# Second tile's attention inside the first output projection of a transformer block, and an earlier load of x

### What is the reference?

```python
mod = silu(c) @ W_mod + b_mod
sh_msa, sc_msa, g_msa, sh_mlp, sc_mlp, g_mlp = split(mod, 6)
x = x + g_msa * attention(layernorm(x) * (1 + sc_msa) + sh_msa, W_qkv, W_out, b_out)
h = layernorm(x) * (1 + sc_mlp) + sh_mlp
x = x + g_mlp * (gelu(h @ W1 + b1) @ W2 + b2)      # gelu exact; attention: softmax(q k^T / 8) v per head
```

### What does the change do?

Bank order: `qk5` moves between `o0` and `o1` in `UNITS`. TensorE in a loop step: `attend(0)` moves behind `ff2(0)`, `attend(1)` between the two halves of `project_out(0)`, and `project_qk(5)` ahead of `project_out(1)`; in step 0 only `project_qk(5)` moves. VectorE: the biases of `ff2(0)` and of the first projection are added in the matching places, and in step 0 the layer norm and the turning of step 2's x come before the last weights are split. GpSimd's root for it moves with them, and the load of that x goes ahead of the last weight loads.

```diff
--- before.py
+++ after.py
@@ -30,7 +30,7 @@
 
 
 UNITS = ["v0", "ln2t", "v1", "v2", "v3", "ff1_0", "ff1_1", "ff1_2", "ff1_3", "qk0", "qk1", "qk2", "qk3", "qk4",
-         "ff2_0", "ff2_1", "o0", "o1", "qk5", "qk6", "qk7"]
+         "ff2_0", "ff2_1", "o0", "qk5", "o1", "qk6", "qk7"]
 BANK = {unit: i % 3 for i, unit in enumerate(UNITS)}
 BANK["ln1t"] = 1
 
@@ -327,9 +327,9 @@
             sp.wait_ge(stored, 16)
             load_res(0, Turn(1, 0))
             load_gate(gate2, 1, 0, gate2_in)
+            load_x(2, Turn(3, 2))
             for i in range(6, SMALL):
                 load_small(i)
-            load_x(2, Turn(3, 2))
             sort_features(1, 64)
             load_x(3, Turn(4, 3))
 
@@ -514,9 +514,10 @@
                 pe.wait_ge(w_hi_made, parts)
                 pe.wait_ge(w_lo_made, parts)
 
-            def left_by_step(this):
-
-                for u in range(5, 8):
+            def left_by_step(prev, this):
+
+                drained[BANK["o1"]] = (o_biased[1], prev.made)
+                for u in range(6, 8):
                     drained[BANK[f"qk{u}"]] = (qk_made[u], this.made)
 
             def first_step():
@@ -546,14 +547,15 @@
                 split(OUT_PARTS)
                 project_out(0, this)
                 attend(1, this)
+                project_qk(5, nxt)
                 project_out(1, this)
-                for u in range(5, 8):
+                for u in range(6, 8):
                     project_qk(u, nxt)
 
             def step(s):
                 prev, this, nxt = turns(pe, s)
                 sent = pe.snap(s * 64)
-                left_by_step(this)
+                left_by_step(prev, this)
                 values(0, this)
                 scores(0, this)
                 rows2_transposed(prev)
@@ -565,18 +567,20 @@
                     ff1(u, prev)
                 for u in range(5):
                     project_qk(u, nxt)
+                ff2(0, prev)
                 attend(0, this, sent)
-                ff2(0, prev)
                 ff2(1, prev)
-                project_out(0, this)
+                project_out(0, this, pairs=range(0, HP))
                 attend(1, this, sent)
+                project_out(0, this, pairs=range(HP, PAIRS))
+                project_qk(5, nxt)
                 project_out(1, this)
-                for u in range(5, 8):
+                for u in range(6, 8):
                     project_qk(u, nxt)
 
             def last_step():
                 prev, this, _ = turns(pe, STEPS - 1)
-                left_by_step(this)
+                left_by_step(prev, this)
                 values(0, this)
                 scores(0, this)
                 rows2_transposed(prev)
@@ -1000,22 +1004,22 @@
                 att_low(0, 0, this)
                 split_low(V_PARTS + 7)
                 att_low(0, 1, this)
-                for i in range(8, 10):
-                    split_low(V_PARTS + i)
+                split_low(V_PARTS + 8)
+                far = far_turn(dve, 0)
+                ln1_stats(far, 48)
+                split_low(V_PARTS + 9)
+                ln1_rows(far)
+                turn_rows1(far)
                 split_low(V_PARTS + 10)
                 project_biased(0, this)
                 split_low(V_PARTS + 11)
                 att_low(1, 0, this)
                 att_low(1, 1, this)
-                far = far_turn(dve, 0)
                 ln2_stats(0, this)
                 ln2_rows(0, this)
                 project_biased(1, this)
-                ln1_stats(far, 48)
                 ln2_stats(1, this)
-                ln1_rows(far)
                 ln2_rows(1, this)
-                turn_rows1(far)
 
             def step(s):
                 prev, this, nxt = turns(dve, s)
@@ -1050,13 +1054,13 @@
                 dve.wait_ge(written[0], stores)
                 ln1_rows(far)
                 turn_rows1(far)
+                mlp_biased(0, prev, stores)
                 att_low(0, 0, this)
                 att_low(0, 1, this)
-                mlp_biased(0, prev, stores)
                 mlp_biased(1, prev, stores)
-                project_biased(0, this)
                 att_low(1, 0, this)
                 att_low(1, 1, this)
+                project_biased(0, this)
                 ln2_stats(0, this)
                 ln2_rows(0, this)
                 project_biased(1, this)
@@ -1217,12 +1221,12 @@
                 shift1(1, nxt)
                 normalise_probs(1, 0, this)
                 normalise_probs(1, 1, this)
+                ln1_root(far_turn(pool, 0))
                 pool.wait_ge(gate1_in, 32)
                 pool.wait_ge(xres_in, 16)
                 attention_sum(0, this)
                 ln2_root(0, this)
                 attention_sum(1, this)
-                ln1_root(far_turn(pool, 0))
                 ln2_root(1, this)
 
             def step(s):
```

### What does the profiler show before the change?

One profiled execution on the slowest core, in us unless ns is written; L12 is line 12 of the kernel. 1 busy time (PEld: TensorE's weight loads), 2 busy tenths in 40 slices (PEclk: granted clock), 3 DMA queues, 4 the chain that ended last, 5 costly groups with the idle time before them and its releaser, 6 DMA issues.

```text
span 746.4 us, 20485 instructions
## 1 busy us (share of the span) xinstructions
PE 679.0 (91%) x8462; PEld 633.5 (85%) x8462; DVE 466.3 (62%) x876; ACT 308.2 (41%) x537; POOL 235.3 (32%) x327
## 2 busy tenths in 40 slices
PE   6977789989899898989989898998989989898997
PEld 5876688988889798888988888898988979888897
DVE  5563755839466583856749376583946758385564
ACT  3562424426162451626336163442616245162442
POOL 2023232242333324233332424234233332323232
PEclk9999899999999999999999999999999999999999
DMA  8530242341404324050431414233140432415101
GB/s 280 159 102 18 68 127 75 104 107 56 126 28 132 79 88 117 34 152 31 126 84 68 114 35 137 67 118 93 56 126 28 129 82 84 115 40 152 32 2 43
DMA packets 98850, 67.46 MB, mean 90 GB/s; under 512 B 55056, under 2 KB 93392, under 8 KB 98832
## 3 DMA queue, kind: packets, MB, share of 16 engines
q1 hardware_dynamic: 98832, 67.21, 31.1%
HBM read 44.25 MB, written 22.94 MB: 90 GB/s over the span
## 4 chain that ended last, share of the span: by engine, by line
PE 50%; DVE 22%; DMA 12%; ACT 6%; issue 5%; SPq 3%; POOL 1%; DVEq 0%; POOLq 0%
PE dense L376 42%; DMA probs_t<-turned_rows 6%; DMA turned_rows<-xn 5%; PE att L376 5%; DVE probs L839 4%; DVE row_max L834 4%; DVE h_lo L906 4%; DVE xn L935 3%; DVE att_lo L943 3%; PE scores L376 2%; SPq L294 2%; ACT h_hi L663 2%; DVE g_hi L920 1%; ACT probs L672 1%; DVE h L876 1%
## 5 line engine op out<-in xcount | busy, mean ns | idle before, releaser
L376 PE MATMUL dense<-h_hi,wqkv_hi 128*128 128x256 f32 x512 | 148.7, 290 | 0.8 <-DVE h_lo L906 0.8
L376 PE MATMUL dense<-h_lo,wqkv_hi 128*128 128x256 f32 x512 | 145.5, 284 | 0.0
L376 PE MATMUL dense<-h_hi,wqkv_lo 128*128 128x256 f32 x512 | 145.3, 284 | 0.0
L659 ACT ACTIVATE qk<-dense 128x512 f32<-128x512 f32 x128 | 74.9, 598 | 164.0 <-PE dense L376 164.0
L1182 POOL TENSOR_TENSOR probs<-probs,row_inv 128x512 f32<-128x512 f32 x64 | 69.1, 1083 | 176.0 <-DVE row_inv L847 176.0
L376 PE MATMUL dense<-wout_hi,att_hi 128*128 128x256 f32 x256 | 79.4, 310 | 32.8 <-DVE att_lo L943 32.0
L376 PEld LDWEIGHTS dense<-h_hi,wqkv_hi 128*128 128x128 f32 x512 | 98.8, 193 | 5.6 <-ACT gelu L691 2.1
L376 PEld LDWEIGHTS dense<-h_lo,wqkv_hi 128*128 128x128 f32 x512 | 98.9, 193 | 0.0
L376 PEld LDWEIGHTS dense<-h_hi,wqkv_lo 128*128 128x128 f32 x512 | 98.8, 193 | 0.0
L659 ACT ACTIVATE att_hi<-att 128x512 fp32r<-128x512 f32 x64 | 34.8, 595 | 142.7 <-PE att L376 142.7
L376 PEld LDWEIGHTS dense<-wout_hi,att_hi 128*128 128x128 f32 x256 | 54.8, 214 | 34.7 <-issue 34.6
(11 more groups left out here) (105 smaller groups left out, 1562.7 us busy)
## 6 DMA issues: line engine op xcount, KB each, us to landing
probs_t<-turned_rows SPq DMA_DIRECT2D x112, 128.0 KB, 2.8
gate<-gate_rows SPq DMA_DIRECT2D x64, 128.0 KB, 3.1
turned_rows<-xn SPq DMA_DIRECT2D x14, 512.0 KB, 2.7
turned_rows<-probs SPq DMA_DIRECT2D x14, 512.0 KB, 2.7
x_ln<-in_x_dram SPq DMA_DIRECT2D x18, 256.0 KB, 2.9
x_res<-in_x_dram SPq DMA_DIRECT2D x16, 256.0 KB, 2.7
features<-x_ln SPq DMA_DIRECT2D x60, 64.0 KB, 2.2
h<-features SPq DMA_DIRECT2D x60, 64.0 KB, 2.5
```

The source lines that it names most:

```text
L376: return nc.tensor.matmul(ps, a, b, start=start, stop=stop)
L659: nc.scalar.activation(dst, src, ACT.Copy).then_inc(made, 1)
```

### How fast was the old version?

| what | before |
|---|---|
| time, median of 3 runs | 749.94 us (748.8 to 751.93) |
| the profiled execution, its own time | 748.24 us |
| its span in the trace | 746.4 us |
| mean granted TensorE clock | 0.977 |
| TensorE (PE) busy | 679.0 us, 91% |
| VectorE (DVE) busy | 466.3 us, 62% |
| ScalarE (ACT) busy | 308.2 us, 41% |
| GpSimd (POOL) busy | 235.3 us, 32% |

### What was expected?

TensorE bounds the 14-step loop. Savings of 44.1 us (13 steps), 11.7 (step 1), about 1.5 (step 0) and about 1.4 (last projection block) sum to 58.7, or 691 us; keeping 2 back gives 693, between 685 and 706.

### What happened to the run time?

Faster: a run takes 8.3% less time than it did.

The changed kernel takes 688.38 us (median of 4 runs, 688.03 to 688.73) against 750.93 us for the kernel before on the same chip (748.8 to 752.75): a ratio of 0.917, with a 95% interval of 0.914 to 0.920. Its profiled execution took 688.64 us, with a span of 686.8 us. VectorE, ScalarE and GpSimd are busy for the same time as before within 0.8 us each; TensorE (PE) does the same 8462 matmuls in 665.0 us of busy time instead of 679.0.

What follows compares the result with a forecast made beforehand.

Steps and rivals of the forecast that it cites:

- What fills the stop: Between the second attention and its projection, half the first projection and qk5, about 1.5 us each, cover the 2.13 us.
- The step's length: A loop step at full clock loses both stops, 2.58 us, and goes from 43.45 to 40.87 us.
- The clock: Over 13 loop steps averaging 0.81 us above a full-clock step, the granted clock stays at 1.00 without the att_lo stop.
- The first attention behind ff2: In each loop step, 24 ff2 products, about 3 us, ahead of the first attention cover its 0.45 us probabilities wait.
- The early x: In step 1, 52.53 us long, earlier features of step 2's x end VectorE's lateness: 11.7 us less.
- the reserve: Small new stops, at no named place, may keep 2 us of the summed gain of 58.7 us.
- The way to no gain: Stop moves to tile 2's probabilities or step-edge layer-norm rows; clock falls throughout: about 750 us; within half a per cent 0.03.
- The spare there: In VectorE's queue order, each hand-over has half a microsecond to a microsecond to spare.

### Why was the prediction right?

**The main cause** of the gain of 62.6 us (750.93 to 688.38 us) is that TensorE no longer stands 2.1 us in each step between the second tile's attention and its projection, waiting for att_lo, the low part of the attention's result that VectorE makes. With that one stop put back into the changed kernel the time was 742.09 us, 53.7 us more: 32.0 us of stop instead of 0.5, and the rest, some 22 us, slow clock, as the block of 66 products behind the stop then took 10.2 us instead of 8.8 in every step. From the kernel before to the changed one the traces are 59.6 us apart: 31.5 us less wait for att_lo, 7.2 less for the features of step 2's x, 7.1 less for the first attention's probabilities, and 14.0 less of TensorE's busy time.

**What fills the stop.** The prediction counted half a projection and one qk unit, about 1.5 us each, against a chain of 2.1 us. The trace shows 2.9 us for the two. Both are needed: with the qk unit (`qk5`) back behind the projection a stop of 0.51 us came back in each loop step and the kernel took 701.15 us, and in step 0 of the changed kernel, where only that unit stands there, 0.5 us is left. With both, att_lo is done 0.9 us before it is wanted.

**The step's length.** The forecast was 40.87 us, the two waits of 2.13 and 0.45 us taken off a full-clock step of 43.45. The trace shows 40.77 us. The difference, 0.1 us a step, is TensorE's own busy time, which fell from 40.59 to 40.50 us a step at full clock.

**The clock.** The prediction held that the granted clock falls after the att_lo stop and would stay at 1.00 without it. It does: the mean went from 0.977 to 0.999, with 1.00 in the steps of the loop, and TensorE's busy time fell by 14.0 us with the same matmuls. The changed kernel with the stop put back, at 0.965 in all runs, shows that this stop alone brings the clock down. The Trainium skill says on the page "TensorE: Matmul & The Clock Gate", in the section "HAM oscillation — how this bites in real kernels", that in a kernel there DMA waits between groups of matmuls let the clock fall so that each group after one starts slowly, and that the loss is paid again in every round. This case's traces agree on the slow group, behind a wait for VectorE: 1.4 us more for the same 66 products behind a 2.1 us stop. On every round they agree only for the changed kernel with the stop put back; in the traced execution of the kernel before it was 8 of the loop's 14 steps.

**The first attention behind ff2.** The 0.45 us stop for the turned probabilities was counted by its length, 0.45 us a step. With that attention moved back ahead of ff2 of the first tile the changed kernel took 696.36 us, 8.0 us more: 0.47 us in a typical step and 1.3 in step 1, so the count was somewhat low. One thing was not foreseen: this part gives nothing while the larger stop stands. With step 2's x loaded and normalised earlier and nothing else changed, the kernel took 740.95 us, 0.988 of the kernel before; with the first attention moved as well, and the stop behind the second one left, it took 742.09 us, 0.989 of it. In the traces the clock fell in 8 of the loop's 14 steps in the first of these kernels and in all 14 in the second, which took back what the 0.45 us gave.

**The early x.** The prediction put step 1 at 11.7 us less (52.53 to 40.87) and named the wait for the features of step 2's x as the reason. By its own figures only 9.1 of them are step 1's excess over a full-clock step of 43.45; the other 2.6 are the two stops that every step loses. Step 1 did lose 11.7 us by the traces. With that x loaded, normalised and turned earlier and nothing else changed, step 1 lost 8.1 us in the trace and the kernel 10.0 us between medians; taken out of the changed kernel, the early x cost 9.9 us (698.27 against 688.38). So 9.1 is right within what the runs can tell. Its reason was not the whole of it: the wait was 7.2 us, and another 1.35 us was slow clock, as TensorE was busy for 41.95 us in step 1 of the kernel before, at a mean granted clock of 0.94, and for 40.60 at 1.00 with the early x.

**The step that was off** is the reserve: 2 us were kept for small new stops, and none came. The sum without it, 691 us, was still 2.9 us above the measured 688.38. The two spans differ by 59.6 us, 0.9 more than the sum of 58.7: steps 2 to 14 gave 45.3 us instead of 44.1, and step 0 and the end together 2.6 instead of 2.9. Most of the rest is the kernel before itself: its executions took 746.8 to 753.0 us, at mean clocks of 0.978 to 0.970, and the one in the trace (748.24 us, at 0.977) is among the faster ones, so the sum was made with less slow clock than most executions have.

**The way to no gain** that was named, a stop moved to the probabilities of tile 2 or to the layer norm's rows at the step's edge, did not come: in the trace TensorE waits for neither. The spare there was forecast at half a microsecond to a microsecond, and is 1.0 us at the step's edge and 0.9 at att_lo.

What stays open is why the clock fell in 8 of 14 steps of the kernel before, and in all 14 of the changed kernel with the same 2.1 us stop put back; no run here separates the cause.

### What carries over to other kernels?

Where one engine is nearly full, look for the place at which it hands work out and waits for it to come back, and put independent work of at least the length of that round trip between the two: here 2.9 us of matmuls between an attention and its projection covered a 2.1 us round trip through two other engines, and half of that work left 0.5 us open in every step. Price a stop of TensorE by its length and by the slow block behind it, from the rows: here 2.1 us cost 3.6 us in a step in which the clock fell. Remove the stop that brings the clock down first: here a smaller one taken away ahead of it gave nothing.

### What did the runs show of the hardware?

The busy time of a matmul engine isn't its work: 8462 matmuls were 679.0 us busy before and 665.0 after, and the share rose from 91% to 97%. The Trainium skill says on the page "Trainium Kernel Development and Optimization", in the section "Performance Expectations", that matmul busy time is a bad measure of how near a kernel is to its bound, because matmuls are pipelined. The trace agrees that it is a bad measure, here for another reason: at the slow clock the same work counts longer as busy, 1.4 to 1.5 us in each of eight blocks of the kernel before (10.2 or 10.3 us against 8.8) and 1.35 us in its step 1, some 13 of the 14 us. And the same stop had two prices: 2.1 us let the clock fall in 8 of 14 steps in the trace of the kernel before, whose executions took 746.8 to 753.0 us, but in every step of the changed kernel with that stop put back, whose four runs lie within 1.1 us.
